# Transposes by TensorE replaced by transposing DMA transfers in an eight-core attention and soft-MoE kernel

## What was changed

g and z are no longer turned by TensorE and copied by ScalarE. ScalarE issues transposing DMA transfers instead, SBUF to SBUF: eight of 128 KB for g behind the v groups, four of 256 KB for z behind the last hv GELU. The turned z lies in v_tm, so it waits until the v sums (acc_add) have read v. TensorE computes o ahead of the state update; the logits stand behind g, and the slot sums behind hq. VectorE's 16 state additions go in fours between the norms of the four tiles. The load of Sbf, the exponentials and a few loads of the last block move accordingly.

```diff
     v_tm = sb("v_tm", [128, NT, C], BF16)
+    zT = v_tm
-    zT = gX[:, :].rearrange("p (t n) -> p t n", n=C)
...
@@ GpSimd, per block
             rstd1(b, 2)
-            rstd_z(b, 2)
             if b < last:
                 g.wait_ge(v_su, 16 * (b + 1))
                 g.wait_ge(pe_o, 8 * (b + 1))
                 g.dma_start(out=Sbf[:, :, :], in_=S32[:, :, :]).then_inc(d_s, 16)
+            rstd_z(b, 2)
...
@@ SyncE, last block
-        for e in range(8, 16):
+        for e in range(8, 14):
             load_w2e(e)
...
+        s.wait_ge(pe_lg, ntile)
+        for e in range(14, 16):
+            load_w2e(e)
...
@@ TensorE, per block
                 hk_groups(b)
-                hv_groups(b, 0, 6)
-                z_transposes(b - 1)
-                hv_groups(b, 6, 8)
-                logit_groups(b - 1)
+                hv_groups(b)
                 vgamma_groups(b)
...
             g_groups(b)
             if b > 0:
+                logit_groups(b - 1)
+            hq_groups(b)
+            if b > 0:
                 slot_groups(b - 1)
-            hq_groups(b)
             v_groups(b)
             t.wait_ge(a_g, 8 * (b + 1))
-            if b < last:
-                g_transposes(b)
             score_groups(b)
+            o_groups(b)
             if b < last:
                 s_groups(b)
-            o_groups(b)
-        z_transposes(last)
         logit_groups(last)
         slot_groups(last)
...
@@ ScalarE
-        def z_out(b):
+        def turn_z(b):
+            if b < last:
+                sc.wait_ge(v_acc, b + 1)
+            else:
+                sc.wait_ge(pe_o, 8 * nblk)
             for ti in range(NT):
-                sc.wait_ge(pe_xt, NT * b + ti + 1)
-                sc.copy(out=zT[:, ti, :], in_=bank16(where[("xt", b, ti)])).then_inc(a_xt, 1)
+                sc.wait_ge(v_z, NT * b + ti + 1)
+                sc.dma_start_transpose(out=zT[:, ti, :].rearrange("p (k n) -> p k n", n=128), in_=z_t[:, ti, :]).then_inc(d_zt[ti], 16)
...
-        def gt_out(b):
-            for jt in range(NT):
-                sc.wait_ge(pe_gt, NT * b + jt + 1)
-                sc.copy(out=g_tm[:, jt, :], in_=bank16(where[("gt", b, jt)])).then_inc(a_gt, 1)
+        def turn_g(b):
+            sc.wait_ge(a_g, 8 * (b + 1))
+            sc.wait_ge(pe_v, 8 * (b + 1))
+            for dk in range(NCH):
+                sc.dma_start_transpose(out=g_tm[:, :, dk * 128:(dk + 1) * 128], in_=g_fm[:, dk, :]).then_inc(d_gt, 16)
...
@@ VectorE, per block
             v_out(b)
             scores_out(b)
-            if b < last:
-                s_add(b)
             o_out(b, 0)
-            for ti in range(NT):
-                first_norm(b, ti)
-                if ti + 1 < NT:
-                    o_out(b, ti + 1)
-                if ti > 0:
-                    second_norm(b, ti - 1)
-                residual(b, ti)
+            first_norm(b, 0)
+            o_out(b, 1)
+            residual(b, 0)
+            first_norm(b, 1)
+            o_out(b, 2)
+            second_norm(b, 0)
+            o_out(b, 3)
+            s_add(b, 0, 4)
+            residual(b, 1)
+            s_add(b, 4, 8)
+            second_norm(b, 1)
+            s_add(b, 8, 12)
+            first_norm(b, 2)
+            s_add(b, 12, 16)
+            residual(b, 2)
+            first_norm(b, 3)
+            second_norm(b, 2)
+            residual(b, 3)
             if b < last:
                 acc_add(b, 0)
             second_norm(b, 3)
```

More of the change, by code:

```diff
@@ L233, in build_nc @@
     d_z = [sem(f"d_z{i}") for i in range(NT)]
+    d_zt = [sem(f"d_zt{i}") for i in range(NT)]
+    d_gt = sem("d_gt")
     d_e = sem("d_e")
@@ L258, in build_nc @@
     pe_v = sem("pe_v")
-    pe_gt = sem("pe_gt")
     pe_sc = sem("pe_sc")
@@ L264, in build_nc @@
     pe_ga = sem("pe_ga")
-    pe_xt = sem("pe_xt")
     pe_lg = sem("pe_lg")
@@ L281, in build_nc @@
     a_g = sem("a_g")
-    a_gt = sem("a_gt")
     a_vg = sem("a_vg")
-    a_xt = sem("a_xt")
     a_exp = sem("a_exp")
@@ L596, in take, with hidden @@
             return n % 8
-        def hidden(kind, b, n0, src_x, done, read, lo=0, hi=8):
-            for m in range(lo, hi):
+        def hidden(kind, b, n0, src_x, done, read):
+            for m in range(8):
                 if m % 4 == 0:
@@ L612, in hk_groups, with hv_groups @@
             hidden("hk", b, 10 * b + K0, x_fm, pe_hk, a_hk)
-        def hv_groups(b, lo=0, hi=8):
-            hidden("hv", b, 10 * b + V0, x_fm, pe_hv, a_hv, lo, hi)
+        def hv_groups(b):
+            hidden("hv", b, 10 * b + V0, x_fm, pe_hv, a_hv)
         def hq_groups(b):
@@ L651, in v_groups @@
                 mm.then_inc(pe_v, 1)
-        def g_transposes(b):
-            for jt in range(NT):
[L655 to L658, removed]
         def score_groups(b):
@@ L669, in s_groups @@
         def s_groups(b):
-            t.wait_ge(a_gt, NT * (b + 1))
+            t.wait_ge(d_gt, 16 * 8 * (b + 1))
             t.wait_ge(v_v, 8 * (b + 1))
@@ L684, in o_groups @@
             for ti in range(NT):
-                t.wait_ge(v_sc, NT * b + ti + 1)
                 for dvh in range(2):
@@ L691, in o_groups @@
                             t.matmul(p, hA[:, kc, ti * 128:(ti + 1) * 128], Sbf[:, kc, sl], start=(kc == 0), stop=False)
+                    t.wait_ge(v_sc, NT * b + ti + 1)
                     for jt in range(ti + 1):
@@ L702, in vgamma_groups @@
                 t.matmul(p, ones[:, :], acc16[:, dvh * 512:(dvh + 1) * 512], start=True, stop=True).then_inc(pe_vg, 1)
-        def z_transposes(b):
-            for ti in range(NT):
[L706 to L710, removed]
         def logit_groups(b):
@@ L715, in logit_groups @@
             for ti in range(NT):
-                t.wait_ge(a_xt, NT * b + ti + 1)
+                t.wait_ge(d_zt[ti], 16 * (b + 1))
                 p = bank(take(("lg", b, ti), a_exp, NT * b + ti + 1))
@@ L939, in _ @@
                 squares(b - 1, 3)
-            gelu("hv", b, 4, 6, hv, b1v, pe_hv, a_hv)
+            gelu("hv", b, 4, 8, hv, b1v, pe_hv, a_hv)
             if b > 0:
-                z_out(b - 1)
-            gelu("hv", b, 6, 8, hv, b1v, pe_hv, a_hv)
+                turn_z(b - 1)
             if b == 0:
@@ L952, in _ @@
                 vgamma_out(b)
+            g_out(b)
+            if b > 0:
                 load_table(SET_LNEXP)
                 exps(b - 1)
-            g_out(b)
-            if b > 0:
                 load_table(SET_GELU)
@@ L959, in _ @@
             if b < last:
-                gt_out(b)
+                turn_g(b)
         for ti in range(NT):
             squares(last, ti)
-        z_out(last)
+        turn_z(last)
         load_table(SET_LNEXP)
@@ L1067, in scores_out, with s_add @@
                                        op0=ALU.add, op1=ALU.mult).then_inc(v_sc, 1)
-        def s_add(b):
-            if b > 0:
+        def s_add(b, lo, hi):
+            if b == last:
+                return
+            if b > 0 and lo == 0:
                 v.wait_ge(d_s, 16 * b)
-            for m in range(16):
+            for m in range(lo, hi):
                 dk, dvh = divmod(m, 2)
@@ L1209, in _ @@
         for b in range(nblk):
+            gamma_out(b)
             if b > 0:
                 lengths(b - 1)
-            gamma_out(b)
-            if b > 0:
                 slots_out(b - 1)
```

## What the kernel has to compute

```
x  (4, 8192, 1024) f32
q, k, v = gelu(x @ W1 + b1) @ W2 + b2              # one MLP each
scores  = tril(q k^T / sqrt(1024*2048));  out = scores v      # linear attention, no softmax
x  = layernorm(x + layernorm(out))
xn = layernorm(x)                                  # = z in the kernel
logits = (xn/|xn|) (mu/|mu|);  e = exp(logits)     # dispatch over tokens, combine over slots
slots  = e^T xn;  slot_out = expert MLP(slots);  out = layernorm(x + combine slot_out)
```

## Baseline

| | |
|---|---|
| time, median of 3 runs | 2155.43 us |
| the profiled execution: time, span of its slowest core | 2155.98 us, 2154.4 us |
| PE busy | 1989.0 us (92%) |
| DVE / ACT / POOL busy | 1044.1 (48%) / 698.1 (32%) / 435.5 us (20%) |
| granted TensorE clock, mean | 0.976 |
| PE busy from 1000 to 1850 us | 846.24 of 850 us |
| mean DMA share from 150 to 1000 us, from 1000 to 1850 us | 0.66, 0.55 |
| longest waits of PE | 69.0 us once in the start, 25.3 us in twelve pieces in the final stage, 18.1 us for z in the last block |

### One profiled run, no edit

The page is one execution under the profiler, slowest core; times in us unless marked ns, Lnnn a source line. Parts: engine busy times, 40 slices in busy tenths (PEclk is TensorE's granted clock), DMA queues, the critical chain, the costliest instruction groups (busy, mean ns, idle before and its releaser), DMA issues.

```text
span 2154.4 us, 32047 instructions; the slowest of 8 cores (2145.4 to 2154.4 us)
## 1 busy us (share of the span) xinstructions
PE 1989.0 (92%) x11171; PEld 969.2 (45%) x11171; DVE 1044.1 (48%) x1678; ACT 698.1 (32%) x1093; POOL 435.5 (20%) x484
## 2 busy tenths in 40 slices
PE   0799999999999999999999999999999999998564
PEld 0344444444444444444444444444444444444321
DVE  0106445372827365463718273554728172645356
ACT  0321414233241505142331415152432315051356
POOL 0010303022221213031221212030212212031431
PEclk9999999999999999999999999999999999999687
DMA  9844777757575767667575627373553626286377
GB/s 168 221 143 117 216 137 198 148 136 193 110 211 103 213 122 215 137 172 161 126 202 103 218 57 216 97 201 118 144 174 82 216 57 205 82 236 212 108 241 264
DMA packets 65850, 349.12 MB, mean 162 GB/s; under 512 B 8448, under 2 KB 8592, under 8 KB 38304
## 3 DMA queue, kind: packets, MB, share of 16 engines
q1 hardware_dynamic: 56800, 258.70, 37.7%
q0 software_dynamic: 8896, 88.38, 23.3%
HBM read 313.79 MB, written 65.01 MB: 176 GB/s over the span
## 4 chain that ended last, share of the span: by engine, by line
PE 89%; another core or an unknown queue 3%; DVE 2%; issue 2%; ACT 2%; DMA 1%; POOL 0%; DVEq 0%; ACTq 0%; POOLq 0%; SPq 0%
PE ps L606 30%; PE ps L628 10%; PE ps L649 10%; PE ps L676 10%; PE ps L691 9%; PE ps L665 3%; PE ps L719 3%; PE ps L693 3%; PE ps L734 3%; PE ps L709 1%; PE ps L759 1%; PE ps L657 1%; DMA OUT<-Sbf 1%; PE ps L834 1%
## 5 line engine op out<-in xcount | busy, mean ns | idle before, releaser
L606 PE MATMUL ps<-x_fm,wring 128*128 128x512 bf16 x3072 | 674.3, 380 | 6.5 <-DVE o_t L1110 6.5
L606 PEld LDWEIGHTS ps<-x_fm,wring 128*128 128x128 bf16 x3072 | 300.6, 98 | 368.3 <-issue 11.9
L876 ACT ACTIVATE hA<-ps,colsS 128x512 bf16<-128x512 f32 x256 | 176.1, 688 | 814.2 <-PE ps L606 814.2
L1055 DVE TENSOR_TENSOR v_tm<-ps,b2vS 128x512 bf16<-128x512 f32 x128 | 88.5, 692 | 369.9 <-PE ps L649 369.9
L628 PE MATMUL ps<-hA,wring 128*128 128x512 bf16 x1024 | 228.1, 381 | 8.0 <-ACT e_t L905 8.0
L691 PE MATMUL ps<-Sbf,hA 128*128 128x512 bf16 x960 | 226.8, 379 | 0.0
L649 PE MATMUL ps<-wring,hB 128*128 128x512 bf16 x1024 | 223.6, 379 | 0.0
L676 PE MATMUL ps<-v_tm,hB 128*128 128x512 bf16 x960 | 209.6, 379 | 0.0
L368 POOL TENSOR_SCALAR rst<-mv 128x1 f32<-128x1 f32 x64 | 78.2, 1222 | 636.8 <-DVE mv L1097 635.6
L1080 DVE TENSOR_TENSOR S<-ps,S 128x512 f32<-128x512 f32 x224 | 155.0, 692 | 42.4 <-PE ps L676 42.3
L628 PEld LDWEIGHTS ps<-hA,wring 128*128 128x128 bf16 x1024 | 98.3, 98 | 130.2 <-issue 17.8
(11 more groups left out here) (162 smaller groups left out, 1931.5 us busy)
## 6 DMA issues: line engine op xcount, KB each, us to landing
wring<-wd SPq DMA_DIRECT2D x150, 1024.0 KB, 7.3
x_tm<-x SPq DMA_DIRECT2D x64, 512.0 KB, 11.3
Sbf<-S POOLq DMA_DIRECT2D x15, 2048.0 KB, 14.2
x_fm<-xT POOLq DMA_DIRECT2D x16, 1024.0 KB, 10.7
zdram<-z_t SPq DMA_DIRECT2D x64, 256.0 KB, 6.8
OUT<-Sbf SPq DMA_DIRECT2D x32, 512.0 KB, 5.3
wd<-wring SPq DMA_DIRECT2D x10, 1024.0 KB, 10.8
w1eb<-w1e POOLq DMA_DIRECT2D x16, 512.0 KB, 20.4
```

The lines of the kernel that those rows point to most:

```text
L606: mm = t.matmul(p, w[:, kc, (m % 4) * 128:(m % 4 + 1) * 128], src_x[:, kc, :], start=(kc == 0), stop=(kc == NCH - 1))
L876: sc.activation(out=dst[:, m, :], in_=bank(where[(kind, b, m)]), func=AF.Gelu, bias=bias[:, m:m + 1]).then_inc(done, 1)
L1055: v.tensor_tensor(out=v_tm[:, ti, sl], in0=bank(where[("v", b, m)]), in1=b2v[:, sl], op=ALU.add).then_inc(v_v, 1)
```

## Timing with the edit

Slower: a run takes 7.9% more time than it did.

The change made the kernel slower: 1.0787 times the time before, with a 95% interval from 1.0686 to 1.0888. The profiled execution took 2315.87 us against 2155.98 us. (The median of all its runs, 2390.08 us, is higher, since in some executions one die ran at a lower clock; the ratio leaves those out.)

A forecast was written before the change was run, and what follows sets the result against it. It took TensorE to bound the block loop (PE busy 846.24 of 850 us). 2155 - 62 (transposes) + 8 (new waits) + 6 (last block) = 2107 us, with small weight waits 2110 us; range 2088 to 2225 us.

The forecast's parts named there:

- what comes off TensorE: Block loop: both kinds of transposes leave TensorE, 62 us in all, 1.8 us each per block, and come off the time.
- the sum of 2107 us: Whole kernel: 2155 - 62 + 8 + 6 us, before small waits for weights bring it to 2110 us.
- 14 us of waits: New waits: 8 us over the blocks from VectorE's smaller slack, about 6 us for z in the last block.
- the order: Block loop: the rest of TensorE's work is only reordered; no cost of its own beyond new waits.
- the wait for the sums of v: State additions delay VectorE's v sums, leaving about 2 us of slack, partly eaten by GELUs; 0.5 us per block, 8 us.
- 6 us more: Last block: z is turned only behind all squares and nothing hides the transfer, about 6 us.
- a transfer up to about twice as slow stays hidden: g has about 22 us, z about 14 us; plain 1 MB lands in 7.3 us, so transposing transfers up to twice that hide.
- the opposite case: Slow transposing transfers share DMA engines with loads; z or Q weights 6 us late in 15 blocks, 2200 us; slower chance 0.27.

## Afterwards

### Why the prediction was wrong

**The main cause.** The change took 2316 instead of 2156 us in the profiled executions because ScalarE was held up while it issued the transposing transfers beside other queues' loads, and TensorE waited for it: 114.1 us for ScalarE's copies and 35.2 us for the turned g, with slower matmuls behind each wait that was read. The four issues for z took 15 to 20 us per block beside the loads of x and the Q weights, and 6 us once these waited; the eight for g took 24 to 26 us beside the casting loads of the expert weights, and 11 us without. With the loads beside z issued later, and nothing else moved, the kernel took 1.0155 times the time before instead of 1.0787, with the casting loads beside g issued later 1.0471, and with both 0.9763, or 2108.88 us.

**Right: what comes off TensorE.** The prediction took 62 us of transposes off, 1.8 us of each kind per block. The loop with both collisions moved away has a block of 115.8 us (from one g issue to the next, 1218.24 to 1334.00 us) against 119.38 us before, 3.6 us less. That this kernel's 2108.88 us lie so near the sum of 2107 us is in part luck: PE's idle time rose by 5.8 us where the sum had 14 us of waits, and the matmuls that are left took 7.5 us more, for which it had no term.

**Right: the order, and by luck the wait for the sums of v.** The prediction counted 0.5 us of wait per block for them, 8 us in all; measured were 7.0 us in 13 waits. The 0.5 us were not worked out: its sum left about 2 us of slack, of which the GELUs that stand before ScalarE's squares would eat some. They ate all of it. VectorE's wait for the buffer that a square still reads grew by 3.2 us (a block before, a block after):

```profile
1061.79 0.69 DVE L1147 TENSOR_TENSOR zg_t<-z_t,gamS 128x1024 bf16<-128x1024 bf16 x1 [1.08 <-ACT zg_t L884]
1159.51 0.69 DVE L1137 TENSOR_TENSOR zg_t<-z_t,gamS 128x1024 bf16<-128x1024 bf16 x1 [4.26 <-ACT zg_t L866]
```

In the last block it counted 6 us more; the wait for z's logits there is 29.5 us, where before PE waited 18.1 us for z and 2.0 us for ScalarE's copy and worked 3.6 us at the transposes, so 5.8 us more. With the new order alone, and both turns made by TensorE again, the kernel took 1.0061 times the time before.

**Wrong: "a transfer up to about twice as slow stays hidden".** This step set the cost of the new transfers at nothing. It asked only whether the turned data arrives in time, 14 us for z and 22 us for g, and set the landing of a plain transfer beside it. The data did arrive about so: median landing 4.8 and 5.2 us, and z was late in no block but the last. What had no term in the sum was the issuing engine: a transfer that can't be issued stops everything behind it in ScalarE's program. Behind z stand the copy of the v sums and the copies of g out of PSUM, so TensorE ran out of banks after five of eight g groups and waited 114.1 us in 15 blocks, 7.6 us each. With the loads kept away from z these waits were gone entirely. For g the data itself came late, since the last of its eight transfers was issued only 24 us after the first: 35.2 us of waits in eight blocks, none in these blocks with the casting loads moved.

**Half right: the opposite case.** As its strongest way to the other side the prediction named the collision, and the place: z beside the loads of weights and x, at 6 us in each of 15 blocks and 2200 us in all. It had the wrong victim (z or the Q weights late, where it was ScalarE that stood still, for waits of 7.6 us), no word on the casting loads beside g and their 35.2 us, and no term for the 63.9 us by which the matmuls that are left became slower.

**Missing: the clock.** Behind both waits that were read TensorE ran at a lower granted clock: 0.60 in the 7 us behind a wait of 4.33 us, and 0.79 in the 6.6 us behind one of 5.91 us; in the 10 us behind the first of these stretches it was 1.00. The 10179 matmuls that are left were busy for 1990.8 us in the changed kernel and 1934.4 us with both collisions moved away, at mean clocks of 0.936 and 0.973. So the bill of the change reads: 62.1 us of transposes saved, 63.9 us lost again to slower matmuls (56.4 us of them came back with both collisions moved away), 158.1 us of idle time more, in all 159.9 us on the span.

The Trainium skill, on its page "DMA: Bandwidth & Descriptors", section "Issuing engines are not separate DMA queues", says that transfers from ScalarE, SyncE and GpSimd run on the same 16 DMA engines and interleave, and that the sequencer time to initiate one is usually small relative to the transfer. The first half agrees with the traces: moving another queue's loads shortened ScalarE's issue from 15.32 to 6.00 us. The second does not hold for these transfers: beside other queues' loads a single issue took up to 15.2 us, where the median from issue to landing was 4.8 us.

What stays open is by which resource the issue is held (room in a queue, or the bandwidth of the engines); the runs only show that the long issues go when the neighbours are moved. Busy DMA engines do not mark a long issue by themselves: their share was 1.02 in the long issue for z (1173.3 to 1182.7 us, 365 GB/s) and 0.81 in the long one for g (1103.4 to 1118.3 us, 157 GB/s), but 1.00 as well during the 6.00 us with the loads kept away (136 GB/s). Nor does every load hold the issue: in the last block of the changed kernel four loads of 512 KB, issued 3 to 5 us ahead, landed after 5.8 us (median), and the four issues for z took 6.8 us. How much has to be under way was not measured. Whether the loads of x or the Q weights matter more beside z was not separated.

### What to carry to other kernels

Price a transfer twice: once for its landing, and once for the engine that issues it, because everything behind it in that engine's program waits for the issue. Before putting transfers on a compute engine's queue, look at what the other queues issue in the same microseconds, and at what stands next in that engine's program: here two waits that keep the other queues' loads away from the transposing transfers turned a loss of 7.9% into a gain of 2.4%. And where a kernel is bound by TensorE, count a new wait at more than its length, because the matmuls behind it can be slower: here that cost 63.9 us, about what the transposes had saved.

### What the runs showed of the hardware

- Where no issue was held up, one issue of a transposing transfer takes about 1.4 us for 128 KB (11.05 us for eight) and 1.3 to 1.7 us for 256 KB (5.3 to 6.4 us for four with the loads kept away, 6.8 us in the last block of the changed kernel): the size hardly matters between these two, so the larger transfers turn more per microsecond of ScalarE.
- A single issue took up to 15.2 us for g and 14.4 us for z beside other queues' loads, always an early one of its series, while those behind it took 1.3 to 3 us again. Beside four loads of 512 KB, in the last block, none was held.
- After idling for 4 to 6 us TensorE came back at a lower granted clock (0.60 and 0.79 over the next 7 us). The state update's 64 matmuls took 16.66 instead of 13.98 us.
